# Node stage of a graph network: all A blocks ahead of all B blocks, and the normalization ahead of the copy of the products

**Trace summary.** The page is one execution under the profiler, slowest core; times in us unless marked ns, Lnnn a source line. Parts: engine busy times, 40 slices in busy tenths (PEclk is TensorE's granted clock), DMA queues, the critical chain, the costliest instruction groups (busy, mean ns, idle before and its releaser), DMA issues. The chain is left out here.

```text
span 1373.4 us, 21415 instructions
## 1 busy us (share of the span) xinstructions
PE 1141.2 (83%) x4757; PEld 514.8 (37%) x4757; DVE 779.0 (57%) x2205; ACT 672.8 (49%) x1668; POOL 769.5 (56%) x649
## 2 busy tenths in 40 slices
PE   5477777777889348879999999999999899699996
PEld 4344333333666213333222222222233333255654
DVE  8399889988433075305555555555566566233454
ACT  2356445444233124436776677777787787111011
POOL 0188888888888410063676776777666563213222
PEclk9779889889999769999999999999999999899998
DMA  9778777767887488285888888888998885000000
GB/s 343 246 122 139 123 119 127 115 102 122 123 122 112 68 278 281 111 295 150 255 256 254 254 251 266 265 263 260 272 272 261 242 267 173 26 23 24 25 16 32
DMA packets 134057, 242.15 MB, mean 176 GB/s; under 512 B 23492, under 2 KB 72005, under 8 KB 133148
## 3 DMA queue, kind: packets, MB, share of 16 engines
q0 software_dynamic: 62512, 136.01, 43.0%
q1 hardware_dynamic: 70444, 94.28, 22.6%
q10 hardware_dynamic: 960, 10.35, 1.9%
HBM read 184.00 MB, written 56.56 MB: 175 GB/s over the span
## 5 line engine op out<-in xcount | busy, mean ns | idle before, releaser
L1430 PE MATMUL ps_p_ma<-rhs_ma,lhs_ma 97*128 97x512 f32 x784 | 406.5, 629 | 33.9 <-DVE gatA L1281 17.0
L1208 POOL DMA_INDIRECT gatA<-A_scratch,sci x324 | 309.9, 956 | 202.1 <-PE ps_s_ma L1441 84.1
L830 POOL DMA_INDIRECT table_scratch<-msg_q,idx_q x204 | 333.2, 1633 | 83.9 <-issue 57.8
L1367 ACT ACTIVATE gatA<-gatA 128x512 f32<-128x512 f32 x324 | 200.4, 619 | 118.0 <-DVE gatA L1281 117.8
L1281 DVE TENSOR_TENSOR gatA<-ps_p_ma,gatA 128x512 f32<-128x512 f32 x324 | 214.8, 681 | 62.0 <-PE ps_p_ma L1430 61.6
L1430 PEld LDWEIGHTS ps_p_ma<-rhs_ma,lhs_ma 97*128 97x128 f32 x784 | 122.8, 191 | 273.1 <-issue 186.9
L750 PE MATMUL ps_k_d<-kr_d,lw_d 128*128 128x250 f32 (+3 forms) x376 | 147.7, 510 | 69.3 <-DVE M L608 35.6
L1299 DVE TENSOR_TENSOR M<-ps_s_ma,M 128x128 f32 x264 | 75.3, 285 | 133.5 <-PE ps_s_ma L1447 130.6
L1357 ACT ACTIVATE lhs_ma<-drow_ma,nwin 32x128 f32<-32x128 int32 (+1 forms) x264 | 116.1, 440 | 11.8 <-DMA drow_ma<-in_dst_row 11.7
L750 PEld LDWEIGHTS ps_k_d<-kr_d,lw_d 128*128 128x128 f32 x376 | 70.3, 217 | 123.0 <-ACT lw_d L672 68.8
L686 ACT COPY msg_q<-ps_m_q 128x1024 f32<-128x1024 f32 x51 | 51.6, 1012 | 126.0 <-DMA table_scratch<-msg_q,idx_q 70.7
(11 more groups left out here) (154 smaller groups left out, 1458.7 us busy)
## 6 DMA issues: line engine op xcount, KB each, us to landing
rhs_ma<-B_scratch SPq DMA_DIRECT2D x264, 64.0 KB
srow_q<-in_src_row SPq DMA_DIRECT2D x51, 256.0 KB, 4.1
lhs_ma<-in_eaT SPq DMA_DIRECT2D x98, 128.0 KB
table_scratch<-M ACTq DMA_DIRECT2D x3, 3328.0 KB, 16.0
win_q<-xk_scratch SPq DMA_DIRECT2D x204, 32.0 KB
A_scratch<-wts SPq DMA_DIRECT2D x25, 256.0 KB, 2.1
B_scratch<-wts SPq DMA_DIRECT2D x25, 256.0 KB, 4.1
drow_ma<-in_dst_row SPq DMA_DIRECT2D x98, 64.0 KB
```

Source lines behind the costliest of these rows:

```text
L830: pool.indirect_dma_start(table[table_of[i]][:, :], bass.IndirectOffsetOnAxis(ap=idx[:, i % (4 * IQ):i % (4 * IQ) + 1], axis=0), msg[:, s, ...
L1208: pool.indirect_dma_start(gat(t), None, A_d[:, :], bass.IndirectOffsetOnAxis(ap=sci[:, t:t + 1], axis=0)).then_inc(m_gat[t % NGAT], 16)
L1367: act.activation(gat(t), gat(t), ACT.Relu).then_inc(m_relu, 1)
L1430: pe.matmul(ps_p[:, t % PB, :], lhs[0:SW + EA + 1, t % (4 * NQ), :], rhs[0:SW + EA + 1, b % 8, :], start=True, stop=True).then_inc(m_prod, 1)
```

**Old kernel.**

| what | us |
|---|---|
| median of 3 runs | 1377.42 (1374.12 to 1382.03) |
| the profiled execution's own time | 1375.27 |
| its span | 1373.4 |
| TensorE busy, share of the span | 1141.2, 83% |
| L1406 products of the node stage, TensorE, 200 records, 4 per block | 93.3 in all |
| L1336 ScalarE copy of a product, 50 of them | 0.585 each |
| L1330 ScalarE copy of a transposed block, 25 of them | 0.375 each |
| L1325 ScalarE normalization of a block, 25 of them | 0.602 each |
| L1208 GpSimd gather, issue of one | about 0.95 each |
| first and last start of a product copy (L1336) | 498.9 and 608.2 |

**Reference program.**

```python
# layer 0
agg = segment_sum(edge_weight[:, None] * x[dst], src)      # edge_row = src, edge_col = dst
x = layernorm(x + relu(agg @ kernel + bias))
# layer 1
m_in = concatenate([x[src], x[dst], edge_attr])            # 256 + 256 + 64
m = relu(m_in @ eW1 + eb1) @ eW2 + eb2
agg = segment_sum(m, dst)
h_upd = relu(concatenate([x, agg]) @ nW1 + nb1) @ nW2 + nb2
x = layernorm(layer_norm(x + h_upd, ln_gamma, ln_beta))
```

**Modification.** The list of operations becomes all A, then all B; and ScalarE normalizes block b+2 before it copies the product of block b, where it did so after.

```diff
-        ab_ops = []
-        for b in range(NB):
-            ab_ops.append(("A", b))
-            if b % 2 and b >= 3:
-                ab_ops.append(("B", (b - 3) // 2))
-        ab_ops += [("B", b) for b in range((NB - 3) // 2, NB)]
-        assert sorted(ab_ops) == sorted([(z, b) for z in "AB" for b in range(NB)])
+        ab_ops = [(z, b) for z in "AB" for b in range(NB)]
...
                             for i, (z, b) in enumerate(ab_ops):
                                 if z == "A" and b + 1 < NB:
                                     transposed(b + 1)
-                                evacuated(i)
                                 if z == "A" and b + 2 < NB:
                                     norm(b + 2)
+                                evacuated(i)
```

**Estimate beforehand.** The prediction took TensorE to set the pace where the change acts. Gains of 10.5 us in the node stage and 3 us in its tail gave 1377.4 - 13.5 = 1364 us, range 1357 to 1371.

**Outcome.** New time over old: 0.9895, so faster.

The kernel went from 1377.19 us to 1362.41 us (medians of 4 runs each, interleaved; after 1360.96 to 1366.73, before 1374.12 to 1382.03). The ratio is 0.9895, with a 95% interval of 0.9858 to 0.9932: 14.5 us faster, between 9 and 20. The profiled execution took 1363.36 us, with a span of 1361.5; the span of before was 1373.4, so the two traces differ by 11.9 us.

A forecast was written before the change was run, and what follows sets the result against it.

The forecast's parts named there:

- The wait is gone because ScalarE's work fits: A blocks, node stage: ScalarE's 1.56 us fits under TensorE's 1.95 per A; some 14 waits go, 17 to 18 us.
- The new list moves no work, and takes away a cover: Node stage: the order of A and B takes no work off TensorE, but removes B blocks that covered late data.
- One stall of 4 to 5 us ahead of block 10 and 1 to 2 us at the start: A blocks: TensorE wants block 10 near 519, before its shift, and loses another 1 or 2 us in the slow start.
- The shift of block 10: VectorE's shift for blocks 10 to 14 was expected near 522.5, where it came at 524.61 before.
- the last load: Last load in the node stage: issued about 7 us earlier than 520.53, after 6 copies instead of 9, later blocks in time.
- The last copy: End of the node stage: A ends near 554.5, 25 B at 1.73 us end near 597.5 instead of 608.1, 10.5 us gained.
- The tail: Node stage's end to first message product: 18 gathers are over before, no longer sharing DMA engines with the last store; 3 us less.
- The way to the other side: A blocks: normalization still too late, 3.3 us per A, stage some 20 us longer, 1398 us; chance of slower 0.04.
- The message stage keeps the gain: Message stage: bound by TensorE, it keeps the gains of node stage and tail, 10.5 and 3 us.

**Why the prediction was right.**

The forecast was 1364 us in a range of 1357 to 1371, 13.5 us faster; measured were 1362.41 us, 14.5 us faster by the ratio. The total came nearer than its terms: the two that were forecast, 10.5 us in the node stage and 3 in its tail, measured 9.0 and 2.25 in the traces, which differ by 11.9 us in all. That the medians came out within 2 us of the forecast is in part luck.

**The main cause.** The kernel became faster because ScalarE no longer holds the normalization of a block behind the copy of a product that TensorE has yet to finish. With that reordering alone, and the old list, the node stage took 110.98 us from the first normalization to the last copy, against 120.95 before, and the kernel 1367.40 us against 1374.61. With the new list alone it took 135.23 us and the kernel 1385.54. With both it took 111.93. (The full change, 1362.41 us, stands against 1377.19 of other runs of the kernel before; the intervals of the ratios, 0.9858 to 0.9932 for it and 0.9911 to 0.9969 for the reordering alone, overlap.) Timeline of ScalarE in the kernel before, ahead of TensorE's transposes of 515.63:

```profile
513.04 0.38 ACT L1330 COPY aggd<-ps_s_ma 128x256 f32<-128x256 f32 x1
514.50 0.58 ACT L1336 COPY wts<-ps_p_ma 128x512 f32<-128x512 f32 x1 [1.08 <-PE ps_p_ma L1406]
514.98 0.60 ACT L1325 ACTIVATE M<-M,shift_ma,rstd_ma 128x256 f32<-128x256 f32 x1
```

The Trainium skill, "PSUM — Partial Sum Buffer", section "Engine vs sequencer instructions", says that ScalarE's queue is strictly first in, first out; the traces agree: before, the normalization started only once the copy ahead of it had begun, and TensorE's next transposes waited 1.17 us for it.

**The wait is gone because ScalarE's work fits: right.** The sum of its three instructions, 1.56 us, was set against the 1.95 us that TensorE needs for one A. In the trace after, A follows A every 1.94 us. Before, 13 waits stood in the node stage after the first product. One costs 1.38 us (two A and one B took 6.98 us with a wait and 5.60 without), 17.9 us in all; 14 and 17 to 18 us had been counted.

**The new list moves no work, and takes away a cover: right, and undersized.** The cover are the B products that stood between the A blocks while data was late. One stall of 4 to 5 us ahead of block 10 and 1 to 2 us at the start were expected, 5 to 7 in all. Four stalls came, ahead of blocks 3, 6, 10 and 15. By the starts of their A blocks against 1.94 us they cost 2.6, 2.7, 2.3 and 1.7 us, 9.3 in all. Taken from the 17.9 us this leaves 8.6 of the 9.0 measured. The step that was off is the size and place of the late data: I followed one part's load, and four parts' shifts came late for their first block. The shift of block 10 was forecast rightly, 522.5 against 523.22; its stall was smaller than forecast because the earlier ones had brought TensorE there near 521.7 and not 519. And the last load went out 3.6 us earlier, not 7 (516.93 against 520.53, after the sixth copy instead of the eighth, where the forecast counted nine), so block 15 was not in time. With the last two loads issued earlier, the sums of block 15's part started 4.2 us earlier in the stage than in the full change (and 2.3 us earlier than with late gathers, where the wait had been 0.97 us), and its wait was gone, which shows its cause; for the others it stays open how much is the load and how much VectorE's own work. The last copy started at 599.78 and not at 597.5, 0.65 of which is the stage's later start.

**The tail: right.** Three us were expected from gathers that are over before the last stores of B; from the last copy to the first message product it went from 9.71 to 7.46 us. With the gathers held back, in otherwise the same kernel, it was 10.29 us. With the list alone it was 7.03, with the reordering on ScalarE alone 9.88.

**What the forecast did not see: the new list also spares a stall.** With the reordering alone, while SyncE spent 12 us issuing the loads of edge weights and features, ScalarE waited 6.16 us for a held-up store in the middle of the A blocks, and TensorE waited 4.54 us for ScalarE; with the slower products behind it that cost about 6.2 us. In the full change the same loads are issued among the B blocks, ScalarE waited 8.54 us, and TensorE did not stop, for a B needs nothing from ScalarE but a free one of the six PSUM buffers. So the list, harmful without the reordering, costs the node stage late data and saves it this stall. The two nearly cancel: 111.93 us against 110.98. That is less than the 1.9 us by which the same code differed between two traces, so no cost of the list in the node stage is shown. Behind the stage the list gives 2.4 us. The stall is read from the traces; no run moved these loads by themselves.

**The way to the other side did not come, but it was real.** It had the normalization still coming late, and every A taking 3.3 us. That is exactly what the list alone shows, 3.33 us per A; it was 11 us slower, where the forecast had 20. The 20 was a guess too high: the kernel with the list alone has 10 waits more than before, 23 for 13, which is 14 us (the stage grew by 14.3), and its tail is 2.7 us shorter.

**The message stage keeps the gain: right.** It took 547.9 us between its first and last product, against 549.2. The 1.3 us less were not forecast, and they are no effect of the change that could be shown: with late gathers it was 547.2 us, with either half of the change alone 547.8 and 547.9, and with the earlier loads 549.9.

The Trainium skill, "Perfetto Trace Analysis", section "Optimization Strategy", says that the same gap repeated on the engine that should be saturated can mean too few buffers for the next tile. Here the gap of 1.17 us repeated 13 times, and it was the order of instructions on another engine: with the same buffers it went away.

**What to carry to other kernels.**

Where the busiest engine shows one short wait again and again, look at what stands ahead of the releaser in the releaser's own queue; an instruction that waits for the busy engine must not stand ahead of one that the busy engine waits for. Before work is regrouped by kind, ask what the mixed order was covering: here B blocks hid late data and the normalization's wait, and without the second edit the first lost 11 us. An engine that has to wait for stores should do so where the busy engine needs nothing from it: the same 12 us of issues on SyncE stopped TensorE among the A blocks and did not among the B blocks. And try the halves of a change by themselves: here one half brought the node stage's gain, and the other the shorter tail. Take a second trace before reading a difference of 1 or 2 us in a stage.

**What the runs showed of the hardware.**

A wait of 2.50 us on TensorE already cost more than itself. After it the products of one block took 3.41 us instead of 1.88, and the windows of the kernel after show the granted clock at half, which is 1.2 of 2.4 GHz (columns: window, its length, busy us and instructions of PE, PEld, DVE, ACT, POOL, granted clock, DMA share, GB/s):

```profile
508.00:512.00 4.00, 1.74 (x5) 0.43 (x3) 3.93 (x6) 1.12 (x3) 0.00 (x0) 1.00 0.91 289
512.00:514.00 2.00, 1.76 (x4) 0.81 (x5) 1.85 (x10) 1.52 (x4) 0.00 (x0) 0.68 1.10 358
514.00:516.00 2.00, 2.00 (x5) 0.86 (x4) 0.00 (x0) 0.04 (x1) 1.17 (x1) 0.50 1.09 347
516.00:520.00 4.00, 4.00 (x14) 1.99 (x13) 2.74 (x2) 2.67 (x7) 0.00 (x0) 0.98 1.00 310
```

After waits of 2.46, 2.17 and 1.55 us in the same trace a block's products took 1.88 us, the length at full clock, and so they did before after those of 1.17 us from the third block's products on. No threshold is drawn from this. With the earlier loads a wait of 3.38 us was followed by 3.62 and 2.73 us for two blocks' products, which took up part of what that edit was expected to give.

Held-up stores did not reach TensorE among the B blocks, and did among the A blocks. While the gathers ran and SyncE issued its loads of edge weights and features, ScalarE waited 8.54 us for a store of B in the kernel after (timeline of ScalarE), and TensorE went on through all 27 remaining products of a block at 1.72 us each (46.52 us, in the first timeline above):

```profile
579.73 1.08 ACT L1330 COPY wts<-ps_p_ma 128x512 f32<-128x512 f32 x2 [8.54 <-DMA B_scratch<-wts]
```

With the gathers held back that ScalarE wait was 0.94 us. The six PSUM buffers took up the difference; the node stage had no such wait before. With the old order of A and B and the normalization ahead of the copy, ScalarE waited 6.16 us with no gather in flight, behind SyncE's issues alone, and there TensorE stopped for 4.54 us, since its next transposes needed a normalization that stood behind the held copy.
